# Second attention of a two-layer vision tower: sine and cosine features from one set of angles

## What was changed

The rows of a chunk now hold two different heads, 64 angles each, with no quarter turn, so a step of 4 heads has one chunk. ScalarE rounds it once, VectorE subtracts once and then takes the absolute value (a bitwise and) into a second buffer. ScalarE takes the sine of the angle, and as cosine the sine of a quarter turn less the absolute angle. TensorE projects two chunks in every second step. The Gram products sum over 64 rows, once for the sines and once for the cosines, in 32 products in place of 16, which go to two PSUM banks by row half. The sine of step n-1 is now placed in step n, after the rounding of step n; the place of the Gram products in the order is as before. Products of constants with unused results are put ahead of the wait for the features: 4 of 128x512 f32 in the first step, 2 in the second, and 4 of 128x256 bf16 in each later one, after a wait for the masking of the step before. The diff is cut to its core.

```diff
-    c[:, C_HEAD:C_HEAD + HC] = np.repeat(HEAD_IN, DH1)[:, None] == np.arange(HC)[None, :]
+    c[:, C_HEAD:C_HEAD + HC] = np.repeat(np.arange(HC), DH1)[:, None] == np.arange(HC)[None, :]
     c[:, C_ROUND] = ROUND
+    c[:, C_TURN] = np.pi / 2
...
-        feat = area_x[:, 0:H1 * 2 * P].rearrange("p (h j n) -> p h j n", h=H1, j=2)
+        feat = area_x[:, 0:4 * 2 * 4 * P].rearrange("p (u f a j n) -> p u f a j n", u=4, f=2, a=2, j=2)
...
-        rfb = sb("rfb", [P, HT, P])
-        rfs = sb("rfs", [P, HT, P])
+        rfb = sb("rfb", [P, 2, P])
+        rfs = sb("rfs", [P, 2, P])
...
-        quarter = sb("quarter", [P, P], BF16)
-        ones_row = sb("ones_row", [P, 4 * P], BF16)
+        va = area_a[:, o:o + 2 * 4 * P].rearrange("p (b n) -> p b n", b=2)
...
-        F_BANK = (1, 2, 6, 4)
+        F_BANK = (1, 2, 6)
         A_BANK = 3
         BLOCKS = [slice(b * BLOCK, (b + 1) * BLOCK) for b in range(NB)]
         HALF = P // 2
@@ -1404,12 +1402,11 @@
 
 
             for n in range(4 * NT):
-                yield "angles", 2 * n
-                yield "angles", 2 * n + 1
+                yield "angles", n
                 if n == 4 * NT - 1:
                     yield "onT", NT - 2
-                yield "sin", 2 * n
-                yield "sin", 2 * n + 1
+                if n:
+                    yield "sin", n - 1
                 if n == 0:
                     yield "values", 0
                 if n >= 3:
@@ -1424,6 +1421,7 @@
                         yield step, (n - behind) // 4
 
             end, last = 4 * NT - 1, NT - 1
+            yield "sin", end
             yield "out", last - 1
             yield "sums", end - 2
             yield "kernel", end
@@ -1455,38 +1453,48 @@
             yield "slot", last
             yield "counts", 0
 
+        IDLE_BANK, IDLE, BUSY = 5, (4, 2), 4
+
         def attn1_pe(pe):
             pe.wait_ge(rfs_ready, 1)
-            pe.wait_ge(filled, 4)
             pe.wait_ge(v_ready, NT)
             for step, n in order1():
                 if step == "angles":
                     if n % 2:
                         continue
 
-                    t, j = n // 8, n % 8
-                    if n >= 4:
-                        pe.wait_ge(F_taken, n - 2)
-                    halves = [(F_BANK[(n + b) % 4], slice(b * HALF, (b + 1) * HALF)) for b in range(2)]
-                    for bank, r in halves:
-                        nc.tensor.matmul(ps[:, bank, :], quarter[r, :], ones_row[r, :], start=True, stop=False)
+                    t, c = n // 4, n % 4 // 2
+                    if n >= 2:
+                        pe.wait_ge(F_taken, 2 * (n - 2) + 1)
                     for a in range(2):
-                        for bank, r in halves:
-                            mm = nc.tensor.matmul(ps[:, bank, a * 2 * P:(a + 1) * 2 * P], rfs[r, SLOT[2 * (j % 4) + a] % HT, :],
-                                                  qkT1[r, t, j // 4, :, :], start=False, stop=(a == 1))
+                        for b in range(2):
+                            r = slice(b * HALF, (b + 1) * HALF)
+                            mm = nc.tensor.matmul(ps[:, F_BANK[(n + b) % 3], a * 2 * P:(a + 1) * 2 * P], rfs[r, a, :],
+                                                  qkT1[r, t, c, :, :], start=True, stop=True)
                             if a == 1:
                                 mm.then_inc(F_full, 1)
                 elif step == "kernel":
-                    g = n % 4
                     if n == 0:
                         pe.wait_ge(qks_ready, 1)
-                    pe.wait_ge(feat_ready, 2 * n + 2)
+                    if n < len(IDLE):
+                        for _ in range(IDLE[n]):
+                            nc.tensor.matmul(ps[:, IDLE_BANK, 0:2 * D], ident, const[:, 0:2 * D], start=True, stop=True)
+                    else:
+                        pe.wait_ge(A_taken, n)
+                        for _ in range(BUSY):
+                            nc.tensor.matmul(ps[:, A_BANK, 2 * BLOCK:2 * BLOCK + 2 * P], ones,
+                                             before_ones[:].rearrange("p a b -> p (a b)"), start=True, stop=True)
+                    pe.wait_ge(feat_ready, n + 1)
                     if n:
                         pe.wait_ge(A_taken, n)
-                    for a in range(4):
-                        for b in BLOCKS:
-                            mm = nc.tensor.matmul(ps[b, A_BANK, a * BLOCK:(a + 1) * BLOCK], feat[:, 4 * g + a, 1, b],
-                                                  feat[:, 4 * g + a, 0, b], start=True, stop=True)
+                    for a in range(2):
+                        for f in range(2):
+                            for b in BLOCKS:
+                                for j in range(2):
+                                    r = slice(j * HALF, (j + 1) * HALF)
+                                    mm = nc.tensor.matmul(ps[b, A_BANK + j, a * BLOCK:(a + 1) * BLOCK],
+                                                          feat[r, n % 4, f, a, 1, b], feat[r, n % 4, f, a, 0, b],
+                                                          start=(f == 0), stop=(f == 1), tile_position=(r.start, b.start))
                     mm.then_inc(A_full, 1)
                 elif step == "sums":
                     t, g = n // 4, n % 4
@@ -1498,7 +1506,7 @@
                     for a in range(4):
                         hd = 4 * g + a
                         for b in BLOCKS:
-                            mm = nc.tensor.matmul(ps[b, 5, hd * (DH1 + 1):(hd + 1) * (DH1 + 1)], am[b, n % 2, a, :],
+                            mm = nc.tensor.matmul(ps[b, 5, hd * (DH1 + 1):(hd + 1) * (DH1 + 1)], am[b, n % 2, a % 2, a // 2, :],
                                                   vs1[b, t, hd, :], start=True, stop=True,
                                                   tile_position=(b.start, b.start))
                     mm.then_inc(av_done, 1)
@@ -1535,15 +1543,18 @@
                     act.wait_ge(F_full, n + 1)
                     if n >= 3:
                         act.wait_ge(feat_ready, n - 2)
-                    nc.scalar.activation(vt[:, n % 3, :], ps[:, F_BANK[n % 4], :], ACT.Identity,
+                    nc.scalar.activation(vt[:, n % 3, :], ps[:, F_BANK[n % 3], :], ACT.Identity,
                                          bias=const[:, C_ROUND:C_ROUND + 1]).then_inc(whole_ready, 1)
                 elif step == "sin":
-                    act.wait_ge(F_taken, n + 1)
-                    if n >= 8:
-                        act.wait_ge(A_full, n // 2 - 3)
-                    j = n % 8
-                    nc.scalar.activation(feat[:, 2 * j:2 * j + 2, :, :].rearrange("p a b n -> p (a b n)"),
-                                         vt[:, n % 3, :], ACT.Sin, scale=-SIN_SCALE).then_inc(feat_ready, 1)
+                    act.wait_ge(F_taken, 2 * n + 1)
+                    if n >= 4:
+                        act.wait_ge(A_full, n - 3)
+                    sine, cosine = (feat[:, n % 4, f].rearrange("p a j n -> p (a j n)") for f in range(2))
+                    nc.scalar.activation(sine, vt[:, n % 3, :], ACT.Sin, scale=-SIN_SCALE)
+                    act.wait_ge(F_taken, 2 * n + 2)
+
+                    nc.scalar.activation(cosine, va[:, n % 2, :], ACT.Sin, scale=-TWO_PI,
+                                         bias=const[:, C_TURN:C_TURN + 1]).then_inc(feat_ready, 1)
                 elif step == "onT":
                     act.wait_ge(oT_full, n + 1)
                     nc.scalar.copy(oT[:, 0:KD, :].rearrange("p k n -> p (k n)"), ps[:, 0, 0:D]).then_inc(oT_ready, 1)
@@ -1551,21 +1562,26 @@
                     transpose_act(act, 3, n, RT_BANK[n])
 
         def attn1_dve(dve, st):
-            image = const[:, C_IMAGE:C_IMAGE + BLOCK].unsqueeze(1).to_broadcast([P, 4, BLOCK])
+            image = const[:, C_IMAGE:C_IMAGE + BLOCK].unsqueeze(1).unsqueeze(1).to_broadcast([P, 2, 2, BLOCK])
 
             for step, n in order1():
                 if step == "values":
                     values1_dve(dve, st)
                 elif step == "angles":
                     dve.wait_ge(whole_ready, n + 1)
-                    nc.vector.scalar_tensor_tensor(vt[:, n % 3, :], vt[:, n % 3, :], ROUND, ps[:, F_BANK[n % 4], :],
+                    nc.vector.scalar_tensor_tensor(vt[:, n % 3, :], vt[:, n % 3, :], ROUND, ps[:, F_BANK[n % 3], :],
                                                    ALU.subtract, ALU.subtract).then_inc(F_taken, 1)
+                    dve.wait_ge(F_taken, 2 * n + 1)
+                    if n >= 2:
+                        dve.wait_ge(feat_ready, n - 1)
+                    nc.vector.tensor_scalar(va[:, n % 2, :].bitcast(I32), vt[:, n % 3, :].bitcast(I32), 0x7FFFFFFF, None,
+                                            ALU.bitwise_and).then_inc(F_taken, 1)
                 elif step == "kernel":
                     dve.wait_ge(A_full, n + 1)
                     if n >= 2:
                         dve.wait_ge(av_done, n - 1)
```

(33 more changed lines are left out.)

## The computation

```python
def _phi(x, rf, m):
    norms_sq = jnp.sum(x * x, axis=-1, keepdims=True)
    proj = jnp.einsum('bhtd,md->bhtm', x, rf)
    scale = jnp.exp(-norms_sq * 0.5) / math.sqrt(m)
    return jnp.concatenate([jnp.cos(proj), jnp.sin(proj)], axis=-1) * scale
...
Qf = _phi(Q, rf, m)
Kf = _phi(K, rf, m)
KV = jnp.einsum('bhnd,bhnv->bhdv', Kf, V)
QKV = jnp.einsum('bhnd,bhdv->bhnv', Qf, KV)
K_sum = jnp.sum(Kf, axis=2)
Z = jnp.maximum(jnp.einsum('bhnd,bhd->bhn', Qf, K_sum)[..., None], 1e-06)
out = (QKV / Z).transpose(0, 2, 1, 3).reshape(B, T, D)
return out @ wo.T
```

## Baseline

| what | value |
|---|---|
| time, median of 3 runs (lowest, highest) | 359.3 us (358.7, 363.61) |
| the profiled execution: its own time, its span | 361.89 us, 360.2 us |
| busy share of TensorE, VectorE, ScalarE, GpSimd | 90%, 53%, 48%, 56% |
| second attention's steps, from the first rounding (L1538) to the last Gram products (L1488) | 226.2 to 272.5 us |

### One profiled run, no edit

The page is one execution under the profiler, slowest core; times in us unless marked ns, Lnnn a source line. Parts: engine busy times, 40 slices in busy tenths (PEclk is TensorE's granted clock), DMA queues, the critical chain, the costliest instruction groups (busy, mean ns, idle before and its releaser), DMA issues.

```text
span 360.2 us, 10304 instructions
## 1 busy us (share of the span) xinstructions
PE 323.4 (90%) x4224; PEld 275.9 (77%) x4238; DVE 192.1 (53%) x618; ACT 172.2 (48%) x436; POOL 201.8 (56%) x169
## 2 busy tenths in 40 slices
PE   4999999999987999999998999578888699998975
PEld 3888898778966999999987598355667498987762
DVE  1743214454337456566667710657888644566554
ACT  1145415445142444445445234898892346666550
POOL 0010784344361889999997388000144499998052
PEclk9999999999999899999999689999997679999998
DMA  7999992000062288988763692000010139931123
GB/s 262 432 402 432 421 428 95 31 0 2 29 229 123 79 306 319 380 300 297 257 240 103 211 426 101 2 4 2 4 34 34 44 101 312 316 136 59 37 81 116
DMA packets 15889, 64.72 MB, mean 180 GB/s; under 512 B 2912, under 2 KB 8032, under 8 KB 11104
## 3 DMA queue, kind: packets, MB, share of 16 engines
q1 hardware_dynamic: 14304, 59.83, 43.8%
q0 software_dynamic: 1536, 4.20, 3.7%
HBM read 54.65 MB, written 9.37 MB: 178 GB/s over the span
## 4 chain that ended last, share of the span: by engine, by line
PE 68%; DVE 14%; ACT 8%; issue 4%; DMA 3%; POOL 1%; POOLq 0%; SPq 0%; DVEq 0%; ACTq 0%
PE ps L942 9%; PE ps L944 9%; PE ps L569 9%; PE ps L943 9%; PE ps L576 4%; PE ps L627 4%; PE ps L604 4%; DVE area_a L1561 4%; PE ps L1693 3%; PE ps L1340 3%; PE ps L588 2%; DVE hid L1043 2%; DVE hid L1038 2%; ACT area_a L1538 2%; ACT ps L1009 1%
## 5 line engine op out<-in xcount | busy, mean ns | idle before, releaser
L1195 POOL TENSOR_TENSOR wslot<-wslot 128x1024 bf16<-128x1024 f32 x48 | 89.3, 1901 | 20.0 <-DMA wslot<-blob_dram 15.7
L942 PE MATMUL ps<-xeT,wslot 128*128 128x0 bf16 (+1 forms) x224 | 42.3, 230 | 3.6 <-DVE xeT L1032 3.4
L943 PE MATMUL ps<-xeT,wslot 128*128 128x0 bf16 (+1 forms) x224 | 42.3, 231 | 0.0
L944 PE MATMUL ps<-xeT,wslot 128*128 128x0 bf16 (+1 forms) x224 | 42.3, 231 | 0.0
L1195 POOL TENSOR_TENSOR area_w<-area_w 128x1024 bf16<-128x1024 f32 x20 | 37.2, 1902 | 0.0
L1066 DVE TENSOR_TENSOR ps<-act_g,ps 128x160 f32<-128x160 f32 x64 | 21.0, 328 | 27.0 <-ACT act_g L999 24.9
L1561 DVE SCALAR_TENSOR_TENSOR area_a<-area_a,ps 128x512 f32<-128x512 f32 x32 | 20.5, 682 | 27.8 <-ACT area_a L1538 27.8
L569 PE MATMUL ps<-area_y,area_w 128*128 128x128 f32 x256 | 32.1, 279 | 1.9 <-ACT area_a L655 0.7
L277 POOL TENSOR_TENSOR rstd<-var,root 128x1 f32<-128x1 f32 x10 | 6.1, 608 | 48.5 <-DVE var L269 31.0
L569 PEld LDWEIGHTS ps<-area_y,area_w 128*128 128x128 f32 x256 | 29.7, 192 | 3.6 <-ACT area_a L655 1.4
L942 PE MATMUL ps<-hid,wslot 128*128 128x0 bf16 (+1 forms) x160 | 28.7, 222 | 2.4 <-DVE hid L1038 2.2
(11 more groups left out here) (222 smaller groups left out, 917.3 us busy)
## 6 DMA issues: line engine op xcount, KB each, us to landing
wslot<-blob_dram SPq DMA_DIRECT2D x16, 1024.0 KB, 7.5
wslot<-blob_dram SPq DMA_DIRECT2D x4, 2048.0 KB, 12.4
area_w<-blob_dram SPq DMA_DIRECT2D x6, 1024.0 KB, 10.6
slots_dram<-hid SPq DMA_DIRECT2D x8, 544.0 KB, 10.6
area_q<-blob_dram SPq DMA_DIRECT2D x2, 2048.0 KB, 18.6
area_w<-blob_dram SPq DMA_DIRECT2D x2, 2048.0 KB, 7.7
area_q<-blob_dram SPq DMA_DIRECT2D x2, 1024.0 KB, 19.4
xe<-slots_dram SPq DMA_DIRECT2D x14, 128.0 KB, 2.1
```

The lines of the kernel that those rows point to most:

```text
L942: nc.tensor.matmul(out, high, x_high, start=first, stop=False)
L943: nc.tensor.matmul(out, high, x_low, start=False, stop=False)
L944: return nc.tensor.matmul(out, low, x_high, start=False, stop=last)
L1195: return nc.gpsimd.tensor_tensor(w_low[L][s][:, at], w_at[L][s][:, at], w_high[L][s][:, at], ALU.subtract)
```

## A guess before measuring

The prediction took ScalarE to bound the early steps, with VectorE too in later ones. Holes 10.5, other TensorE work 4 and f32 products 1, less 10.9 saved and 2 in the first step, gave 2.6 us slower: 362 us, between 354 and 369.

## Measured

Change in run time: +1.7%.

The changed kernel takes 369.99 us (median of 4, 365.41 to 373.42) beside 359.0 us (median of 4, 358.43 to 363.61). The ratio of undisturbed executions, which leaves out those more than 1.5% above the fastest of the same kernel (371.02 and 373.42 us of the changed one), is 1.017, with a 95% interval of 1.009 to 1.026: slower by about 6 us. A second measurement on another occasion gave a median of 371.7 us beside 361.7 us. The profiled execution took 371.02 us at a mean granted clock of TensorE of 0.943 (1 is full), its span is 369.3 us.

A forecast was written before the change was run, and what follows sets the result against it.

The forecast's parts named there:

- ScalarE and VectorE would lose about 11 us each, less the absolute values: In the 16 steps: one rounding and one subtraction fewer each, 10.9 us per engine; VectorE gains 0.4 to 0.7 us a step.
- a hole on ScalarE in every second step: After an even step's cosine, ScalarE waits for Gram products and projection: 1.3 to 1.75 us, seven times, 9 to 12 us.
- The term for the other work in TensorE's queue: Later steps: output projection, transposes and routing products in the same TensorE queue add about 4 us.
- given back by the order: Over the steps: sine after the next rounding, Gram products before projections; the resulting ScalarE waits of 9 to 12 us return the saving.
- The f32 constants were to hold up the first Gram products by 1 us: First step: the four f32 products delay the first Gram products by about 1 us.
- The 2 us to be gained in the first step: First step: the second rounding no longer waits, saving about 2 us.
- The way to a clear slowdown: TensorE's clock falls in the seven holes, Gram products and projections double, about 10 us: 371 us; chance 0.18 for over 2% slower.

The follow-up runs named there:

- with the holes closed: Changed kernel with projections ahead of the even Gram products, transposes ahead of the sines, first f32 constants before the second projection, all constants kept: ratio 1.013 (1.007 to 1.020).

## Looking back

### Why the prediction was right in its time, and where a step missed

The forecast was 362 us, slower by 0.8%, with 354 to 369 as range and 0.70 for a change within 2%. Measured were 1.7% (0.9 to 2.6%), about 365 us against 359; the median of all four executions, 370 us, lies 1 us above the range. The direction held, and the range held by the ratio; whether the change costs more or less than 2% the interval leaves open. The size was too small by about 3 us, and that it was not further off is in part luck, as several terms missed both ways.

The main cause: the change takes work from ScalarE and VectorE, which the steps of the second attention hung on, and makes TensorE the limit there. Over 64 rows the features of 4 heads need 32 Gram products a step in place of 16, and products of constants are added, without which TensorE's clock falls. On the chain of waits through the 54.4 us of these steps the Gram products stand with 21.5% = 11.7 us, the constants with 9.0 + 8.0% = 9.2 us. (The f32 ones, 4.9 us of that, ran while ScalarE was still at work on the first steps and held up the Gram products by 0.3 us at most; of the bf16 ones 4.4 us stand on the chain.) Before, the Gram products took TensorE 7.4 us in all and were not among the larger shares of the chain. With projections and transposes moved ahead of the Gram products, so that fewer of these stand between ScalarE and its next angles, the kernel was still at 1.013 (1.007 to 1.020) of the one before; with half of the Gram products left out on top, it fell to 0.990 (0.976 to 1.003), and the steps from 50.8 to 42.7 us.

ScalarE's time adds the steps up, 46.6 us before and 54.4 us after: 9.8 us less work, 5.4 us less waiting for VectorE, 9.3 us more waiting for projections (9.9 in place of 0.6), 9.8 us more waiting for transposed tiles, and 3.8 us more from its last sine or cosine to the end of the Gram products, of which some 1.6 us are TensorE's lower clock at the end, an estimate from like groups at both levels.

Point by point:

- That ScalarE and VectorE would lose about 11 us each, less the absolute values, held nearly: roundings fell from 20.1 to 10.8 us, subtractions from 20.5 to 10.9 us, and 16 absolute values cost 6.8 us, 427 ns each, at the cheap end of the 0.4 to 0.7 us allowed. The subtraction, which also reads PSUM, took 683 ns for the same 512 columns. The Trainium skill, page VectorE: DVE Perf Modes, section Mode 2×_2P — use both read ports for one tensor, has it that an f32 operation with a single source in SBUF runs at twice the rate of one with two tensor sources. The absolute value (here on 32-bit integers) and the subtraction go that way, by a factor of 1.6 and not of 2.
- That the order would open a hole on ScalarE in every second step, seven in all, held in kind. The total of 9.9 us lies within the 9 to 12 us forecast, but by luck: the three early holes were longer than the 1.3 to 1.75 us allowed (2.1, 3.2 and 1.9 us, the second with 1.1 us in which TensorE stood still amid its Gram products), and the four later ones only 0.7 us each, as ScalarE had already waited 1.8 to 2.4 us for a transposed tile just ahead. The Gram products took 0.69 us of the 0.78 us allowed; the projection took 1.16 us until ScalarE could start, not 0.92. (With the forecast's own figures the upper end is 0.78 + 0.92 = 1.70 us.)
- The term for the other work in TensorE's queue (output projection, transposes, routing) was put at 4 us and is the one most under-sized: ScalarE's copies of transposed tiles alone waited 9.8 us.
- The step that missed behind this is what the holes were taken for. The prediction had the saving "given back by the order", as if an engine with time to spare merely stood in the wrong place, and put no price at all on the bf16 constants. In the later steps TensorE had hardly any time to spare: moving the projections alone ahead of the Gram products brought no gain (366.2 to 377.9 us), and moving the transposes, too, left ScalarE waiting for TensorE for 15.7 us in place of 19.7, with TensorE busy for 18.22 of 20 us from 250 to 270 us. The four bf16 constants took 0.54 us a step, and 8.0% of the chain's 54.4 us = 4.4 us in all. That is about the size that was missing, but no run shows it apart: without the constants the clock fell, and without those of the later steps alone the time did not change (1.012 in place of 1.013), as the clock fell there, too (0.67 from 250 to 270 us).
- The f32 constants were to hold up the first Gram products by 1 us. They ended at 232.37 us, with the cosine done at 232.08: 0.3 us at most. The 2 us to be gained in the first step didn't come: the first Gram products began 2.9 us after the first rounding (2.8 us before), the second ones 6.6 us after it (5.8 us before). Not in the forecast's sum are the 5.4 us that ScalarE no longer waited for VectorE, and the 3.8 us at the end.
- The way to a clear slowdown, the clock at its lower level in the holes, came in part: it was 1.00 up to 270 us of the changed kernel, and 0.50 from 276 to 282.5 us, at the end of the steps, which cost some 1.6 us. The constants are what holds off more: without them the granted clock was 0.50 from 230 to 250 us, the steps took 60.4 us and the kernel 1.041 (1.030 to 1.052) of the one before. By the Trainium skill, page TensorE: Matmul & The Clock Gate, section What's actually happening, the array's clock is throttled by default and activity releases it; these two profiles agree, with TensorE busy for 16.41 of 20 us at 1.00 and for 13.19 of 20 us at 0.50. The busy share alone does not tell the level: the kernel before was busy for 14.87 of 20 us at 1.00, the one with early projections and no constants for 15.36 of 20 us at 0.50, where each product also takes longer.

What stays open: the split of the 6 us between order and load. The steps lost 3.6 us when projections and transposes were moved, though that profile had the clock at 0.91 for 20 us and a gap of 1.8 us in issue; the time moved only from 1.017 to 1.013, inside the intervals. Executions of like mean granted clock of TensorE (1 is full), few as they are, put the order at 3.5 to 5.3 us: the changed kernel took 364.44 us at 0.975 and 368.92 us at 0.955; with both moved it took 360.90 us at 0.970 and 363.58 and 365.31 us at 0.956 and 0.957. The kernel before took 358.68 and 358.70 us at 0.973 on the two occasions, so these can be set side by side.

### What to carry to other kernels

Before work is taken off the engines that bind a stage, add up what the others must do in a step afterwards: TensorE was busy for 74% (14.87 of 20 us) and 86% (17.22 of 20 us) of the two halves of these steps, and an engine so near to full takes over as the limit as soon as its own work grows. Less work on TensorE can cost clock, and filler that holds the clock is itself work on the chain; price it wherever TensorE runs behind. A wait behind a queue tells where an engine stands, not why: only a run that reorders and one that removes work can tell order from load.

### What the runs showed of the hardware

- Splitting a sum over 128 rows into two over 64 in different row halves, which can sit side by side in the array, did not come free. Sixteen products of 128 rows by 32 columns took 0.39 us, 24 ns each; 32 of 64 rows took 0.69 us, 22 ns each, so the time went with the count. The Trainium skill, page TensorEngine Tiling (Array Packing), section Theoretical Speedup, gives up to twofold for a small dimension of 64 or less; hardly any of that is seen here at 32 moving columns. Its page TensorE: Matmul & The Clock Gate, section Wait — 56ns, not 53.3ns?, states that starts never come closer than about 25 ns however few the columns. Here each f32 product leaves two records in the trace, 32 in 0.39 us and 64 in 0.69 us, so the starts of records lie 12 and 11 ns apart on average, less than half of that; the measurement decides.
- TensorE's queue stood still once or twice in the middle of a group of Gram products with nothing to wait for, in six of the nine profiles of changed kernels and not in that of before, for 0.97 to 1.79 us: 1.12 us in the changed kernel, 1.79 us with the holes closed, where the gap splits one group of 64 records:

```profile
234.88 0.72 PE L1502 MATMUL ps<-area_x 64*32 64x32 f32 x60
237.39 0.25 PE L1502 MATMUL ps<-area_x 64*32 64x32 f32 x4 [1.79 <-issue]
```

  The trace of DMA queues hints at the reason. Shortly before each of these seven gaps or early in it a 16 KB packet of the instruction queue (q8) landed, which had taken 0.96 to 1.17 us, and each time the products went on 1.25 to 1.45 us after its landing. The changed kernel, with 4708 TensorE instructions in place of 4224, has 39 of these packets in place of 35, and 12 in place of 8 begin in its steps. The two variants with 16 Gram products have 35 and no such gap. That TensorE stood waiting for its own instructions fits all this; no run tried it, and many packets come without a gap. So more and smaller products may cost in this way, too, up to 1.1 us in the changed kernel. Not every profile has the gap, so a comparison of two single profiles can be off by it.
